# One-hot lookups of eleven tables: indices spread by a product, low parts subtracted from a PSUM mirror

## What was changed

Table 9 moves from the one-hot group to the gathered group (eleven one-hot tables, fifteen gathered ones, so 60 gathers). The indices of the one-hot tables come in one DMA to eleven partitions; for each table TensorE multiplies them with a selector, which spreads them over 125 partitions in PSUM, and ScalarE copies them to SBUF as float32 for VectorE's compares. ScalarE also copies each high part to PSUM, in two halves (the mirror), and VectorE subtracts from it in four pieces of 256 columns, each after two compares. The first-layer and second-layer weights are laid out by the host so that each partition's part is in one piece.

```diff
-ONEHOT_TABLES = [9, 11, 13, 16, 17, 19, 20, 21, 22, 23, 24, 25]
+ONEHOT_TABLES = [11, 13, 16, 17, 19, 20, 21, 22, 23, 24, 25]
...
+MATCH_BUFFERS = 3
+LO_EVERY = 2
...
-    sizes = [4, 4, 4, 2] if t < TILES - 1 else [4, 4, 4, 1, 1]
+    sizes = [4, 4, 4, 3] if t < TILES - 1 else [4, 4, 4, 2, 1]
...
-ORDER = [("onehot", 0), ("onehot", 1), ("onehot", 2), ("onehot", 3), ("transpose", 0, 0),
-         ("onehot", 4), ("transpose", 0, 1), ("onehot", 5), ("onehot", 6), ("transpose", 0, 2),
-         ("onehot", 7), ("transpose", 0, 3), ("onehot", 8), ("transpose", 1, 0),
-         ("onehot", 9), ("transpose", 1, 1), ("onehot", 10), ("onehot", 11), ("transpose", 1, 2),
+ORDER = [("ids", 0), ("ids", 1), ("ids", 2), ("onehot", 0), ("ids", 3), ("onehot", 1), ("ids", 4),
+         ("onehot", 2), ("ids", 5), ("transpose", 0, 0), ("onehot", 3), ("ids", 6), ("transpose", 0, 1),
+         ("onehot", 4), ("ids", 7), ("transpose", 0, 2), ("onehot", 5), ("ids", 8), ("transpose", 0, 3),
+         ("onehot", 6), ("ids", 9), ("transpose", 1, 0), ("onehot", 7), ("ids", 10), ("transpose", 1, 1),
+         ("onehot", 8), ("onehot", 9), ("transpose", 1, 2), ("onehot", 10),
...
-        match_ids = sb("match_ids", [P, NH, BATCH], I16)
+        ids_int = sb("ids_int", [NH, BATCH], I32)
+        ids_row = sb("ids_row", [NH, BATCH], F32R)
+        selector = sb("selector", [NH, NH, PARTS_1H], F32R)
+        match_ids = sb("match_ids", [PARTS_1H, MATCH_BUFFERS, BATCH])
...
+        ids_bank = gram_bank
+        hi_mirror = layer1_bank
...
-            def load_match_ids(i):
-                sp.dma_start(match_ids[:, i, :], onehot_ids[i:i + 1, :].to_broadcast([P, BATCH])) \
-                  .then_inc(match_ids_loaded[i], 16)
-
             def load_table(i):
                 if i >= RAW:
-                    sp.wait_ge(lo_ready, i - RAW + 1)
+                    sp.wait_ge(lo_halves, 2 * (i - RAW + 1))
...
             sp.dma_start(gather_ids[:, :, :], ids).then_inc(ids_loaded, 16)
-            load_match_ids(0)
-            load_table(0)
-            load_match_ids(1)
-            load_table(1)
-            load_match_ids(2)
-            load_table(2)
-            load_match_ids(3)
-            load_table(3)
-            for i in range(4, NH):
-                load_match_ids(i)
+            sp.dma_start(ids_int[:, :], onehot_ids).then_inc(ids_int_loaded, 16)
+            for i in range(NH):
                 load_table(i)
                 if i == 5:
                     sp.dma_start(dense_sb[:, :], dense).then_inc(dense_loaded, 16)
-            sp.dma_start(w1_dense_parts[:, :, :], w_dense.rearrange("(a p) n -> p a n", p=P)) \
-              .then_inc(dense_weights_loaded, 16)
-            sp.dma_start(w1_pairs[:, :, :], w_pairs.rearrange("(c p) n -> p c n", c=CHUNKS)) \
-              .then_inc(pair_weights_loaded, 16)
+            sp.dma_start(w1_dense_parts[:, :, :], w_dense).then_inc(dense_weights_loaded, 16)
+            sp.dma_start(w1_pairs[:, :, :], w_pairs).then_inc(pair_weights_loaded, 16)
             sp.dma_start(b1_sb[:, :], b1).then_inc(pair_weights_loaded, 16)
-            sp.dma_start(w2_sb[:, :, :], w2.rearrange("(a p) n -> p a n", p=P)).then_inc(weights23_loaded, 16)
+            sp.dma_start(w2_sb[:, :, :], w2).then_inc(weights23_loaded, 16)
...
+            def fill_ids(i):
+                if i == 0:
+                    pe.wait_ge(selector_ready, 1)
+                    pe.wait_ge(ids_row_ready, 1)
+                if i >= 2:
+                    pe.wait_ge(ids_copied, i - 1)
+                nc.tensor.matmul(ids_bank[i % 2][0:PARTS_1H, :], selector[:, i, :], ids_row[:, :],
+                                 start=True, stop=True).then_inc(ids_filled, 1)
...
-                pe.wait_ge(lo_ready, i + 1)
+                pe.wait_ge(lo_halves, 2 * (i + 1))
...
+            def mirror(i, half):
+                if i >= 1:
+                    act.wait_ge(lo_halves, 2 * (i - 1) + half + 1)
+                act.wait_ge(hi_ready, hi_done(i))
+                nc.scalar.copy(hi_mirror[half][0:PARTS_1H, :],
+                               table_hi[:, i % 2, half * width // 2:(half + 1) * width // 2].bitcast(F32)) \
+                         .then_inc(hi_mirrored, 1)
+            def copy_ids(i):
+                act.wait_ge(ids_filled, i + 1)
+                if i >= MATCH_BUFFERS:
+                    act.wait_ge(onehot_ready, (i - MATCH_BUFFERS + 1) * CHUNKS_1H)
+                nc.scalar.copy(match_ids[:, i % MATCH_BUFFERS, :], ids_bank[i % 2][0:PARTS_1H, :]).then_inc(ids_copied, 1)
             act.wait_ge(row_numbers_ready, 1)
             nc.scalar.activation(act_warm_up[:, :], row_numbers[:, 0:1], ACT.Identity)
+            for i in range(MATCH_BUFFERS):
+                copy_ids(i)
             convert_table(0)
+            mirror(0, 0)
+            mirror(0, 1)
             convert_table(1)
+            mirror(1, 0)
             for step in ORDER:
-                if step[0] == "onehot":
+                if step[0] == "ids" and step[1] >= MATCH_BUFFERS:
+                    copy_ids(step[1])
+                elif step[0] == "onehot":
                     i = step[1]
+                    if i + 1 < NH:
+                        mirror(i + 1, 1)
...
                     if i + 2 < NH:
                         convert_table(i + 2)
                     nc.scalar.copy(emb[:, :, FIRST_1H_SLOT + i, :],
                                    bank_of(step)[:, :].rearrange("d (n j) -> d n j", j=PAIR)).then_inc(unit_copied, 1)
+                    if i + 2 < NH:
+                        mirror(i + 2, 0)
...
+            dve.wait_ge(identity_ready, 1)
+            nc.vector.tensor_copy(selector[:, :, :], identity[0:NH, 0:NH].unsqueeze(2).to_broadcast([NH, NH, PARTS_1H])) \
+                     .then_inc(selector_ready, 1)
+            dve.wait_ge(ids_int_loaded, 16)
+            nc.vector.tensor_copy(ids_row[:, :], ids_int[:, :]).then_inc(ids_row_ready, 1)
             dve.wait_ge(row_numbers_ready, 1)
             for i in range(NH):
-                dve.wait_ge(match_ids_loaded[i], 16)
+                dve.wait_ge(ids_copied, i + 1)
                 if i >= 2:
                     dve.wait_ge(unit_filled, UNIT_OF[("onehot", i - 2)] + 1)
                 for c in range(CHUNKS_1H):
-                    nc.vector.tensor_scalar(onehot[:, i % 2, c, :], match_ids[0:PARTS_1H, i, :],
+                    nc.vector.tensor_scalar(onehot[:, i % 2, c, :], match_ids[:, i % MATCH_BUFFERS, :],
                                             row_numbers[:, c:c + 1], None, ALU.is_equal).then_inc(onehot_ready, 1)
-                dve.wait_ge(hi_ready, hi_done(i))
-                nc.vector.tensor_tensor(table_lo[:, i % 2, :], table_raw[:, i % RAW, :],
-                                        table_hi[:, i % 2, :].bitcast(F32), ALU.subtract).then_inc(lo_ready, 1)
+                    if c % LO_EVERY == LO_EVERY - 1:
+                        half, last_of_half = divmod(c // LO_EVERY, 2)
+                        if not last_of_half:
+                            dve.wait_ge(hi_mirrored, 2 * i + half + 1)
+                        piece = slice((c + 1 - LO_EVERY) * D, (c + 1) * D)
+                        place = (c + 1 - LO_EVERY) * D - half * width // 2
+                        lo = nc.vector.tensor_tensor(table_lo[:, i % 2, piece], table_raw[:, i % RAW, piece],
+                                                     hi_mirror[half][0:PARTS_1H, place:place + LO_EVERY * D],
+                                                     ALU.subtract)
+                        if last_of_half:
+                            lo.then_inc(lo_halves, 1)
...
-        "onehot_ids": np.ascontiguousarray(ids.T[ONEHOT_TABLES].astype(np.int16)),
-        "w_pairs": w1[w_rows],
-        "w_dense": np.concatenate([w1[:D], w1[-D:]]),
+        "onehot_ids": np.ascontiguousarray(ids.T[ONEHOT_TABLES]),
+        "w_pairs": np.ascontiguousarray(w1[w_rows].reshape(CHUNKS, PAIR_PARTS, N1).transpose(1, 0, 2)),
+        "w_dense": np.stack([w1[:D], w1[-D:]], axis=1),
         "b1": np.ascontiguousarray(np.asarray(inputs["b_top1"]).reshape(N1_BLOCKS, P).T),
-        "w2": np.asarray(inputs["W_top2"]),
+        "w2": np.ascontiguousarray(np.asarray(inputs["W_top2"]).reshape(N1_BLOCKS, P, N2).transpose(1, 0, 2)),
```

More of the change, by code:

```diff
@@ L10 @@
 I32 = mybir.dt.int32
-I16 = mybir.dt.int16
 ALU = mybir.AluOpType
@@ L159, in dlrm_tower @@
         hidden2 = sb("hidden2", [P, 2, N2_BLOCKS, P])
-        y_sb = sb("y_sb", [1, BATCH])
+        y_sb = w1_dense_parts[0:1, 0, :]
         def psum(name):
@@ L187, in dlrm_tower @@
         dense_placed = sem("dense_placed")
-        match_ids_loaded = [sem(f"match_ids_loaded{i}") for i in range(NH)]
+        ids_int_loaded = sem("ids_int_loaded")
+        ids_row_ready = sem("ids_row_ready")
+        selector_ready = sem("selector_ready")
+        ids_filled = sem("ids_filled")
+        ids_copied = sem("ids_copied")
         table_loaded = [sem(f"table_loaded{i}") for i in range(NH)]
```

(7 more changed lines are left out.)

## What the kernel has to compute

```python
e = jnp.stack([tbl_0[ids[:, 0]], ..., tbl_25[ids[:, 25]]], axis=1)
combined = jnp.concatenate((dense_features[:, None, :], e), axis=1)
interactions = jnp.einsum('bfd,bgd->bfg', combined, combined)
iu, ju = jnp.triu_indices(27, k=1)
z = jnp.concatenate((dense_features, interactions[:, iu, ju]), axis=1)
h = jnp.concatenate([z, dense_features], axis=1)
h = jnp.maximum(h @ W_top1 + b_top1, 0.0)
h = jnp.maximum(h @ W_top2 + b_top2, 0.0)
y = h @ W_top3
```

## The kernel as it stood

| what | us |
|---|---|
| median of 3 runs | 123.4 (122.66 to 124.03) |
| the profiled execution, its own time | 122.66 |
| span in the profile | 120.8 |
| TensorE busy | 99.6 |
| VectorE busy | 62.4 |
| ScalarE busy | 38.3 |
| GpSimd busy | 83.7 |
| TensorE waiting for gathered rows: total, longest | 8.2, 6.4 |
| GpSimd idle between its gathers (issue): total | 16.8 |
| VectorE waiting for TensorE before the last one-hot table | 6.3 |

### One profiled run, no edit

The page is one execution under the profiler, slowest core; times in us unless marked ns, Lnnn a source line. Parts: engine busy times, 40 slices in busy tenths (PEclk is TensorE's granted clock), DMA queues, the critical chain, the costliest instruction groups (busy, mean ns, idle before and its releaser), DMA issues.

```text
span 120.8 us, 2433 instructions
## 1 busy us (share of the span) xinstructions
PE 99.6 (82%) x984; PEld 82.7 (68%) x984; DVE 62.4 (52%) x132; ACT 38.3 (32%) x65; POOL 83.7 (69%) x68
## 2 busy tenths in 40 slices
PE   4777989999989992069999788848899994999592
PEld 4744868778767760067888668837898973997590
DVE  0499999999999999930591030402121210221023
ACT  4223045573356545020530442114222413321020
POOL 3778788888888978986777767777776770035000
PEclk9999999999999999656999999999999999999999
DMA  1789999999999799611220224435424430023100
GB/s 32 214 215 237 230 240 225 228 239 232 216 218 217 229 277 220 159 52 43 64 52 23 65 49 135 142 95 166 103 66 150 119 74 22 5 84 79 20 5 1
DMA packets 10178, 15.84 MB, mean 131 GB/s; under 512 B 4416, under 2 KB 6477, under 8 KB 10166
## 3 DMA queue, kind: packets, MB, share of 16 engines
q1 hardware_dynamic: 8213, 11.72, 40.6%
q0 software_dynamic: 1952, 3.95, 13.0%
HBM read 14.17 MB, written 1.50 MB: 130 GB/s over the span
## 4 chain that ended last, share of the span: by engine, by line
POOL 65%; issue 15%; DMA 8%; PE 8%; SPq 1%; DVE 1%; ACT 0%
POOL rows L327 65%; PE gram_bank L385 3%; DMA pair_scratch<-gram_rows 3%; PE layer_bank L413 2%; DMA rows<-tbl,gather_ids 2%; DMA pairs<-pair_scratch 2%; PE onehot_bank L427 2%; DMA gather_ids<-ids 1%; SPq L251 1%; SPq L235 1%; DVE gram_rows L472 1%; PE onehot_bank L438 1%; DVE hidden L577 0%; PE transpose_bank L370 0%; ACT emb L506 0%
## 5 line engine op out<-in xcount | busy, mean ns | idle before, releaser
L327 POOL DMA_INDIRECT rows<-tbl,gather_ids x56 | 80.1, 1430 | 17.9 <-issue 16.8
L546 DVE TENSOR_SCALAR onehot<-match_ids,row_numbers 125x512 fp32r<-125x512 int16 x96 | 39.4, 479 | 9.8 <-PE onehot_bank L359 6.3
L355 PE MATMUL onehot_bank<-onehot,table_hi 125*128 125x512 f32 x96 | 26.6, 420 | 2.4 <-ACT table_hi L483 2.0
L359 PE MATMUL onehot_bank<-onehot,table_lo 125*128 125x512 f32 x96 | 24.8, 400 | 0.8 <-DVE table_lo L549 0.7
L355 PEld LDWEIGHTS onehot_bank<-onehot,table_hi 125*128 125x128 f32 x96 | 18.4, 200 | 7.4 <-ACT table_hi L483 3.0
L483 ACT CAST table_hi<-table_raw 125x1024 fp32r<-125x1024 f32 (+1 forms) x13 | 12.8, 984 | 30.7 <-DMA table_raw<-tbl 20.3
L359 PEld LDWEIGHTS onehot_bank<-onehot,table_lo 125*128 125x128 f32 x96 | 17.6, 189 | 7.0 <-DVE table_lo L549 3.5
L385 PE MATMUL gram_bank<-emb 128*54 128x54 f32 x512 | 14.8, 215 | 2.7 <-ACT emb L506 2.3
L385 PEld LDWEIGHTS gram_bank<-emb 128*54 128x54 f32 x512 | 13.9, 129 | 4.1 <-ACT emb L506 3.2
L472 DVE COPY gram_rows<-gram_bank 128x432 f32<-128x432 f32 x8 | 4.9, 608 | 22.7 <-PE gram_bank L385 22.7
L370 PE MATMUL transpose_bank<-identity,rows 128*128 128x128 f32 x56 | 9.7, 289 | 8.2 <-DMA rows<-tbl,gather_ids 8.2
(11 more groups left out here) (25 smaller groups left out, 30.9 us busy)
## 6 DMA issues: line engine op xcount, KB each, us to landing
table_raw<-tbl SPq DMA_DIRECT2D x11, 448.0 KB
match_ids<-onehot_ids SPq DMA_DIRECT2D x12, 128.0 KB, 9.5
pair_scratch<-gram_rows SPq DMA_DIRECT2D x14, 91.1 KB
rows<-tbl,gather_ids POOLq DMA_INDIRECT x56, 7.5
w_pairs<-w_pairs SPq DMA_DIRECT2D x1, 702.0 KB
table_raw<-tbl SPq DMA_DIRECT2D x11, 52.0 KB
pairs<-pair_scratch SPq DMA_DIRECT2D x14, 39.0 KB
w_dense_parts<-w_dense SPq DMA_DIRECT2D x1, 512.0 KB, 7.3
```

Source lines behind the costliest of these rows:

```text
L327: pool.indirect_dma_start(rows[:, t, slot - 1, :], None, tables[GATHER_TABLES[slot - 1]], bass.IndirectOffsetOnAxis(ap=gather_ids[:, t, sl ...
L355: nc.tensor.matmul(bank[:, :], table_hi[:, i % 2, c * D:(c + 1) * D], onehot[:, i % 2, c, :], start=(c == 0), stop=False)
L359: last = nc.tensor.matmul(bank[:, :], table_lo[:, i % 2, c * D:(c + 1) * D], onehot[:, i % 2, c, :], start=False, stop=(c == CHUNKS_1H - 1))
L546: nc.vector.tensor_scalar(onehot[:, i % 2, c, :], match_ids[0:PARTS_1H, i, :], row_numbers[:, c:c + 1], None, ALU.is_equal).then_inc(oneho ...
```

## Expected

GpSimd's gathers were taken to set the end: the last ending 4.8 us earlier despite four added (5.0 us), plus up to 1 us from fuller TensorE and lighter DMA, makes 123.4 us become 118, range 112 to 124.

## Timing with the edit

Change in run time: -1.1%.

The changed kernel takes 122.96 us in the median of 12 runs (121.26 to 124.25), the kernel before 123.4 us (122.63 to 124.03). The ratio is 0.989, with a 95% interval of 0.985 to 0.994: faster by 1.1%, where 4.4% were forecast.

A forecast was written before the change was run, and what follows sets the result against it.

The forecast's parts named there:

- That the gathers set the end: Kernel's end: GpSimd's last gather sets it; ending at 93.5 instead of 98.3 us, it takes 4.8 us off the end.
- That a table would take 4.5 us: One-hot stage: VectorE spends 4.5 us on each of eleven tables, against 4.3 now; four pieces cost 1.5 us for 1.22.
- That the stage would start 1.5 us later: One-hot stage: the first table starts 1.5 us later, since the indices pass TensorE and ScalarE; one-hot work ends near 56 us.
- Why the gathers would be faster: Gathers beside one-hot work: one SBUF operand and compare runs of two leave none over about 2 us, pitch 1.8 for 2.6.
- That TensorE's own work hardly changes: TensorE: sixteen products of a table, 4.2 us, go; eleven spreading products and four transposes come, about 4 us.
- over 1%: Whole kernel: the predicted outcome of being faster by over 1%, given a chance of 0.74.

## Review

### Why the prediction was wrong

**The main cause.** The kernel gained little because the one-hot stage gave back what the freed gathers had gained. With 40 of its 56 gathers left out, the kernel before started its first pair products, which need every one-hot table, at 60.14 us instead of 67.46; the changed kernel, with no wait for a gather, starts them at 66.52. VectorE needs 5.0 us per table there instead of 4.3, and of that 0.5 us are delays by the gathers themselves, which now run beside it without a pause. In the changed kernel with only 16 gathers VectorE's round of two compares and a piece fell from 1.25 to 1.13 us, 4.5 us per table, as soon as the gathers were out. With two pieces of 512 columns instead of four of 256 a table took 4.43 us, the first pair products started at 60.91 and the kernel took 116.59 us against 124.66 before (ratio 0.941, 0.911 to 0.971). With pieces of 2 columns, which leave the low part out and relieve VectorE, they started at 61.28 and the kernel took 115.85 us.

**That the gathers set the end** was the first step to fail. The forecast counted each microsecond off the last gather as one off the time. The last gather now starts at 77.1 us instead of 98.6 (it was forecast to end at 93.5; the forecast also took the last but one, issued at 97.36, for the last), and the last tile's pair products start at 101.78 instead of 101.90. Before the change TensorE's list arrived at the last gathers almost together with them: behind the first pair products it waited for gathered rows only 0.45, 0.36 and 0.94 us. The chain that ended last showed one of two paths of nearly the same length. With only 16 of the 56 gathers the kernel before took 115.66 us against 124.06: 8.4 us was all there was to be had from the gathers, most of it one wait of 6.41 us at 46 to 52 us and the lower clock behind it (eight products in 3.62 us instead of about 2.1, the granted clock 0.68 on the mean from 50 to 60 us).

**That a table would take 4.5 us** was the term of the sum that was mis-sized, and it cost the most. It measured 5.0, and 11 tables times 0.5 are 5.5 us. Taken alone, my price was right: with no gather beside it the table takes 4.5 (8 compares at 0.40 us and four pieces at about 0.33). I had looked only at what VectorE does to the gathers and not at what the gathers do to VectorE. The float32 compares have no part in it; with int16 indices the round was 1.25 us as well.

**That the stage would start 1.5 us later** was low by 2.5 us. VectorE's first compare starts at 6.86 us instead of 4.70, and the first table waits another 1.82 us for the mirror (without the mirror VectorE waited 1.24 us at the same place, for the high part itself). So the last low products start at 63.71 us; with 16 gathers, the kernel before has them at 56.83. The 6.9 us between are 2.2 (later start), 1.8 (mirror) and 11 x 5.0 - 12 x 4.3 = 3.4, less 0.5 by which the first tables of that other run were slower. VectorE's one-hot work was forecast to end near 56 us and ended at 63.6; the two misses, 5.5 and 2.5 us, make up the difference.

**Why the gathers would be faster** was right in direction and half wrong in its reason. The pitch, from one gather to the next, was forecast at 1.8 us and is 1.25. Of the two reasons given, one operand from SBUF and shorter runs of compares, only the first is borne out. With the same four pieces reading both operands from SBUF, and no mirror, a gather took 15.39 us in the one execution of four that was profiled; with the mirror and runs of four compares none took over 1.25 us. That run without the mirror also has no mirror copies on ScalarE; the two were not separated.

**That TensorE's own work hardly changes** did not quite hold. Its busy time rose from 99.6 to 106.3 us. The eleven spreading products took 5.5 us (all the added work was put at about 4), and the one-hot products of eleven tables took 52.0 us, those of twelve 51.4 before, since many were stretched by waits for VectorE and by a lower granted clock (0.62 on the mean from 9 to 18 us, 1.00 before). This did not set the time here, as the pieces of 2 columns show, but it is the next limit: a round of sixteen products, a spreading product and a transpose step takes TensorE 4.67 us, so a faster VectorE alone does not bring the round below that.

The direction was right: 4.4% were forecast and 1.1% measured (0.6 to 1.6), so even "over 1%" is not clear of the noise. That the time fell in the range of 112 to 124 us was luck: two errors cancelled. The last gather starts 21.5 us earlier, which by the forecast's own rule, one for one, would have meant about 102 us. What the new layout of the weights gave was not tried alone; in neither profile does TensorE wait for weights.

### What to carry to other kernels

A chain through one engine says that the engine is on a path that ends last, not that it is the only one: before crediting a gain, look at the stage's other engine and ask how long it waited for the first one. Here those waits, 8.2 us in all, were close to what leaving out 40 gathers gave, 8.4 us. When two engines share something, price both directions: freeing the gathers made them meet VectorE every round. A repeating loop whose period equals that of another engine (here 1.25 us on both) can be a sign that one is holding the other, as it was here; try another piece size before giving up the idea.

### What the runs showed of the hardware

- A gather and a run of VectorE instructions that includes a subtraction with both operands in SBUF can shut the gather out for many instructions: 4.00 and 4.79 us before the change, 15.39 us with four short subtractions per table (one gather of one execution). With one operand in PSUM it did not happen to any of the 60 gathers in the profiles of the four kernels that have all gathers and the mirror (longest gather 1.42 us). The Trainium skill, page "SBUF — State Buffer", section "Who interferes with whom", says that a VectorE instruction with two SBUF inputs contends with a GpSimd instruction that reads SBUF, and that one outside the two-port modes with at most one such input does not. The traces agree for the subtraction. The page lets the lock last one instruction; a gather of 15.39 us spans thirteen rounds of two compares and a subtraction, which a lock of a single instruction does not explain, and what keeps the gather from its turn stays open.
- The compares and the gathers also meet, but mildly. Where they did, a compare took 0.60 us instead of 0.47 or a gather up to 1.25 instead of 0.94. Which of the two paid differed between the kernels with the mirror: with rounds of 1.13 us VectorE was stretched to the gathers' 1.25 and then always paid; with rounds of 2.2 us the gathers paid most of it.
- A VectorE subtraction of 256 columns took 0.40 us with one operand in PSUM and 0.42 with both in SBUF, so reading the mirror costs VectorE nothing, apart from the wait of the first table (1.82 us, against 1.24 without the mirror). It costs ScalarE 13.3 us, which had the time (busy 44%).
